# Gate of batches 0 and 1 inside the last expert unit, the barriers behind it taken out, the scan's last chunks beside the gated stage

### What is the reference?

```python
x = x + tanh(g_xattn[0]) * ssm0(ctx, layernorm(x))      # scan over L, times silu(z), z = layernorm(x)
x = x + tanh(g_ffn[0])   * experts(layernorm(x))        # 2 of 8: gelu(x @ w1 + b1) @ w2 + b2, weighted
x = x + tanh(g_xattn[1]) * ssm1(ctx, layernorm(x))      # y1 = scan; y1 * silu(z), z = layernorm(x)
x = x + tanh(g_ffn[1])   * (fwht(silu(n @ W1.T) * (n @ W3.T)) @ W2.T)   # n = layernorm(x)
# ssm: state = state * exp(d_t * A) + (d_t * u_t) * B_t ;  y_t = sum_n state * C_t
```

### What was edited?

Both barriers are removed. The last expert unit is written out: the moments of batches 0 and 1 are taken in expert units 9 to 11, their layer norm is applied by ScalarE as one activation with scale and bias once the last up tile is done, and their turns, products and additions (the additions now on GpSimd) are put between the unit's 8 down tiles, in the order given. The last four chunks of the scan (124 to 127) and the second turns of batch 1 move into unit 0 of the gated stage. Batch 2's gate is spread over unit 0, batch 3's stands in units 2 and 3, and the eight gated units are unrolled. `w1g` and `w3g` are split by separate steps, and the buffers of the gate move (`gz`, `gx`, `gs`, `y1b`). The diff is cut to its core:

```diff
+    gz = v(pool, 0, TT * L, "p (t d) -> p t d", t=TT)
+    y1b = [v(*((bcf, 2048) if b == 1 else (pool, TT * L)), ET * L, "p (e t) -> p e t", e=ET) for b in range(NB)]
+    gs = b2b
+    gx = v(ptf, 0, 3 * L, "p (s d) -> p s d", s=3)
...
+        def y1_load(b):
+            if b == 0:
+                sp.wait_ge(up_done, 8 * NB * NG + CR_UP)
+            elif b == 1:
+                sp.wait_ge(bx1_done, STEPS - NCH // 2)
+            else:
+                sp.wait_ge(g_added, TT * b)
+            sp.wait_ge(y1_out, 16 * ET * (b + 1))
+            sp.dma_start(y1b[b], d["y1"][ET * b:ET * b + ET].rearrange("e p t -> p e t")).then_inc(y1_in[b], 16)
...
+        in_weights(0)
+        y1_load(0)
+        in_weights3(0)
+        y1_load(1)
+        out_weights(0)
+        in_weights(1)
+        in_weights3(1)
+        y1_load(2)
         y1_store(NB * ET - 1)
-        sp.wait_ge(y1_out, 16 * NB * ET)
-        end_phase(sp, 2)
...
+        def gate_bank(i, use, by, count):
+            pe.wait_ge(*last_use[i])
+            last_use[i] = by, count
+            use_bank[use] = bank[i]
+            return bank[i]
+        def turn_gz(b, q, i):
+            bk = gate_bank(i, ("gz", b, q), g_z, TT * b + q + 1)
+            pe.wait_ge(gz_norm, TT * b + TT)
+            for t in range(TT):
+                last = nc.tensor.transpose(bk[:, t * P:t * P + P], gz[:, t, q * P:q * P + P], ident[:, :])
+            last.then_inc(g_zturned, 1)
+        def turn_gx(b, t, i):
+            bk = gate_bank(i, ("gx", b, t), g_xT, TT * b + t + 1)
+            pe.wait_ge(gx_norm, TT * b + t + 1)
+            turn(bk, gx[:, (TT * b + t) % 3, :], g_xturned)
...
+        def expert_down(w, n):
...
-        end_phase(pe, 2)
...
+        def up(w, n, m):
...
+            if w in (0, NG) and f == 0 and m == 0:
+                pe.wait_ge(g_xT, TT * (HB * hf + g + 1))
...
+                if 8 * w + n < 2:
...
+                else:
+                    pe.wait_ge(c_full, 8 * w + n - 1)
+            wt = (w1g, w3g)[m]
+            for kd in range(KD):
+                last = mm3(bank[2 * m + f % 2][:, :], [wt[:, a, kd, f * P:f * P + P] for a in range(2)],
+                           [xT1[:, HB * hf + g, a, kd, :] for a in range(2)], kd == 0, kd == KD - 1)
+            if m == 1:
+                last.then_inc(c_up, 1)
...
+        def down(w, n):
...
+            if t == 0:
+                pe.wait_ge(c_lo, 8 * w + 4 * g + FT)
...
+            elif n == 1:
+                pe.wait_ge(y_out_ready, NB * ET)
+            else:
+                pe.wait_ge(scan1_done, STEPS)
...
+        sum_chunk(122)
+        turn_gz(0, 0, 0)
+        turn_gz(0, 1, 1)
+        turn_gz(0, 2, 0)
+        turn_gz(0, 3, 1)
+        expert_down(LAST, 0)
+        expert_down(LAST, 1)
+        expert_down(LAST, 2)
+        turn_gz(1, 0, 0)
+        expert_down(LAST, 3)
+        turn_gz(1, 1, 1)
+        turn_gz(1, 2, 0)
+        expert_down(LAST, 4)
+        turn_gz(1, 3, 1)
+        expert_down(LAST, 5)
+        turn_gx(0, 0, 0)
+        turn_gx(0, 1, 1)
+        expert_down(LAST, 6)
+        expert_down(LAST, 7)
+        turn_gx(0, 2, 0)
+        turn_gx(0, 3, 1)
+        sum_chunk(123)
+        up(0, 0, 0)
+        up(0, 0, 1)
+        up(0, 1, 0)
+        up(0, 1, 1)
+        turn_gx(1, 0, 4)
+        up(0, 2, 0)
+        turn_gx(1, 1, 4)
+        up(0, 2, 1)
+        sum_chunk(124)
+        sum_chunk(125)
+        up(0, 3, 0)
+        up(0, 3, 1)
+        turn_gx(1, 2, 4)
+        turn_gx(1, 3, 4)
+        up(0, 4, 0)
+        up(0, 4, 1)
+        sum_chunk(126)
+        turn_gz(2, 0, 4)
+        up(0, 5, 0)
+        up(0, 5, 1)
+        up(0, 6, 0)
+        up(0, 6, 1)
+        turn_gz(2, 1, 4)
+        up(0, 7, 0)
+        up(0, 7, 1)
+        sum_chunk(127)
+        down(0, 0)
+        down(0, 1)
+        down(0, 2)
+        down(0, 3)
+        turn_gz(2, 2, 7)
+        down(0, 4)
+        down(0, 5)
+        down(0, 6)
+        down(0, 7)
+        turn_gz(2, 3, 7)
+        for w in range(1, 2 * NG):
+            for n in range(2 * FT):
+                for m in range(2):
+                    up(w, n, m)
+                if w == 2 and n >= FT:
+                    turn_gz(3, n - FT, 7)
+                if w in (1, 3) and n >= FT:
+                    turn_gx(2 + w // 2, n - FT, 7)
+            for n in range(2 * TT):
+                down(w, n)
...
+        def norm_gz(b, t):
+            act.wait_ge(gz_inv, b + 1)
+            if b:
+                act.wait_ge(g_zturned, TT * b)
+            else:
+                act.wait_ge(up_done, 8 * NB * NG + CR_UP)
+            A(gz[:, t, :], xt_of(b, t), ACT.Identity, bias=gsz[:, b % HB, t:t + 1], scale=grz[:, b % HB, t:t + 1]).then_inc(gz_norm, 1)
...
+        def silu_gz(b, q):
+            n = TT * b + q
+            act.wait_ge(g_zturned, n + 1)
+            if n >= 2:
+                act.wait_ge(g_gated, n - 1)
+            else:
+                act.wait_ge(b2_used, 2 * NB * NG)
+            A(gs[:, n % 2, :], use_bank[("gz", b, q)][:, :], ACT.Silu).then_inc(g_z, 1)
...
+        def norm_gx(b, t):
+            n = TT * b + t
...
+            A(gx[:, n % 3, :], xt_of(b, t), ACT.Identity, bias=gsh[:, t:t + 1], scale=grs[:, t:t + 1]).then_inc(gx_norm, 1)
+        def hi_gx(b, t):
+            act.wait_ge(g_xturned, TT * b + t + 1)
...
+            o = t * P
+            A(xT1[:, b, 0, :, o:o + P], use_bank[("gx", b, t)][:, :].rearrange("p (k t) -> p k t", k=KD), ACT.Copy).then_inc(g_xhi, 1)
...
+        def up_out(w, k):
+            g, f, n = k // FT, k % FT, 8 * w + k
+            act.wait_ge(c_up, n + 1)
...
+            A(sg[:, f % 2, :], bank[f % 2][:, :], ACT.Silu, scale=1 / (S_X * S_W)).then_inc(c_sg, 1)
...
+            act.wait_ge(c_full, n + 1)
+            A(hT[:, 0, g, f, :], h32[:, f % 2], ACT.Copy).then_inc(c_hi, 1)
...
+        split_hi(cw_in, 16, w1g[:, 0], stage, up_done, 8 * NB * NG + CR_UP, w1_hi)
+        norm_gz(0, 0)
+        norm_gz(0, 1)
+        norm_gz(0, 2)
+        norm_gz(0, 3)
+        silu_gz(0, 0)
+        silu_gz(0, 1)
+        silu_gz(0, 2)
+        silu_gz(0, 3)
+        norm_gz(1, 0)
+        exps(124)
+        norm_gz(1, 1)
+        norm_gz(1, 2)
+        norm_gz(1, 3)
+        silu_gz(1, 0)
+        hi_weights3(0)
+        silu_gz(1, 1)
+        std_x(0)
+        silu_gz(1, 2)
+        silu_gz(1, 3)
+        norm_gx(0, 0)
+        norm_gx(0, 1)
+        norm_gx(0, 2)
+        hi_gx(0, 0)
+        hi_gx(0, 1)
+        exps(125)
+        exps(126)
+        norm_gx(0, 3)
+        hi_gx(0, 2)
+        hi_gx(0, 3)
+        std_x(1)
+        exps(127)
+        up_out(0, 0)
+        norm_gx(1, 0)
+        norm_gx(1, 1)
+        hi_gx(1, 0)
+        up_out(0, 1)
+        hi_gx(1, 1)
+        norm_gx(1, 2)
+        up_out(0, 2)
+        norm_gx(1, 3)
+        hi_gx(1, 2)
+        up_out(0, 3)
+        hi_gx(1, 3)
+        std_z(2)
+        norm_gz(2, 0)
+        norm_gz(2, 1)
+        norm_gz(2, 2)
+        norm_gz(2, 3)
+        up_out(0, 4)
+        up_out(0, 5)
+        silu_gz(2, 0)
+        up_out(0, 6)
+        silu_gz(2, 1)
+        up_out(0, 7)
         copy_y(NB * ET - 1)
...
+        def moments_gate(b, to, done):
+            for t in range(TT):
+                ins = V.bn_stats(bnst[:, t, :], xt_of(b, t))
...
+        def moments_z(b):
+            dve.wait_ge(evac_done, 8 * NB * NG // 2 * (b // HB + 1) + CR_EV)
...
+            moments_gate(b, gmz[:, b % HB], gz_stats)
...
+        def gate_y(b, q):
+            n = TT * b + q
+            dve.wait_ge(g_z, n + 1)
+            if q == 0:
+                dve.wait_ge(y1_in[b], 16)
+            V.scalar_tensor_tensor(out=y1b[b][:, :, q * P:q * P + P], in0=gs[:, n % 2, :].rearrange("p (e t) -> p e t", e=ET), scalar=gates[:, 1:2],
+                                   in1=y1b[b][:, :, q * P:q * P + P], op0=ALU.mult, op1=ALU.mult).then_inc(g_gated, 1)
...
+        def moments_x(b):
+            dve.wait_ge(g_added, TT * b + TT)
...
+            moments_gate(b, gmv, gx_stats)
...
+        def lo_gx(b, t):
+            dve.wait_ge(g_xhi, TT * b + t + 1)
+            o = t * P
+            V.tensor_tensor(xT1[:, b, 1, :, o:o + P], use_bank[("gx", b, t)][:, :].rearrange("p (k t) -> p k t", k=KD), xT1[:, b, 0, :, o:o + P],
+                            ALU.subtract).then_inc(g_xT, 1)
...
+                        if w == STATS_Z[0] and c == STATS_Z[1]:
+                            moments_z(0)
+                            moments_z(1)
+                        if w == INV_Z and c == STATS_Z[1]:
+                            invert_z(0)
+                            invert_z(1)
...
+        w = NB * NG - 1
+        for c in range(FT):
+            m = NCH * w + c
...
+            scan(m)
+        def full(w, k):
+            g, f, n = k // FT, k % FT, 8 * w + k
...
+            V.scalar_tensor_tensor(out=h32[:, f % 2], in0=bank[2 + f % 2][:, :], scalar=S_H / (S_X * S_W), in1=sg[:, f % 2, :],
```

(322 more changed lines are left out.)

189 lines of the change are left out of this document (58 added, 131 removed).

### Where does the old version spend its time?

One profiled execution on the slowest core, in us unless ns is written; L12 is line 12 of the kernel. 1 busy time (PEld: TensorE's weight loads), 2 busy tenths in 40 slices (PEclk: granted clock), 3 DMA queues, 4 the chain that ended last, 5 costly groups with the idle time before them and its releaser, 6 DMA issues. The chain is left out here.

```text
span 2057.3 us, 26522 instructions
## 1 busy us (share of the span) xinstructions
PE 1879.9 (91%) x10322; PEld 1131.5 (55%) x10322; DVE 1446.2 (70%) x1385; ACT 1056.2 (51%) x1428; POOL 852.0 (41%) x398
## 2 busy tenths in 40 slices
PE   3998998898989389999999999999929999999999
PEld 1777777776878245555555555555524444444444
DVE  3677776776776389999999999999974444523333
ACT  3776785776675355555555555555433232321222
POOL 1679579568668044555555555555500000000000
PEclk8999998998999599999999999999969999999999
DMA  5113314313312541152217112511022121031111
GB/s 165 66 45 123 110 35 133 124 45 95 104 43 73 196 182 57 57 194 93 78 56 277 57 59 82 219 57 57 26 87 82 62 82 42 19 103 62 61 61 41
DMA packets 92576, 185.69 MB, mean 90 GB/s; under 512 B 10994, under 2 KB 27634, under 8 KB 88370
## 3 DMA queue, kind: packets, MB, share of 16 engines
q1 hardware_dynamic: 92466, 184.20, 25.6%
HBM read 152.32 MB, written 31.85 MB: 90 GB/s over the span
## 5 line engine op out<-in xcount | busy, mean ns | idle before, releaser
L761 PE MATMUL ps<-pool 128*128 128x512 f16 x3840 | 856.5, 381 | 25.2 <-DMA pool<-xT 19.7
L761 PEld LDWEIGHTS ps<-pool 128*128 128x128 f16 x3840 | 377.0, 98 | 453.6 <-issue 27.4
L1753 POOL TENSOR_TENSOR sc<-sc,bc 128x1024 f32<-128x1024 f32 x128 | 301.9, 2358 | 378.0 <-DVE pool L1531 255.3
L1679 POOL TENSOR_TENSOR sc<-sc,bc 128x1024 f32<-128x1024 f32 x128 | 316.1, 2474 | 173.1 <-DVE sc L1349 172.7
L1349 DVE TENSOR_TENSOR_SCAN sc<-sc,ps 128x1024 f32<-128x1024 f32 x128 | 291.5, 2280 | 83.6 <-PE ps L676 73.7
L656 PEld LDWEIGHTS ps<-bc,x_sb 128*128 128x128 f32 x2048 | 260.0, 203 | 65.8 <-issue 47.7
L1513 DVE TENSOR_TENSOR_SCAN sc<-sc,ps 128x1024 f32<-128x1024 f32 x128 | 292.1, 2282 | 4.7 <-issue 0.4
L656 PE MATMUL ps<-bc,x_sb 128*128 128x128 f32 x2048 | 271.5, 289 | 10.3 <-DVE sc L1349 9.1
L1160 ACT ACTIVATE sc<-pt,negA 128x511 f32<-128x511 f32 x256 | 163.7, 710 | 168.4 <-DVE sc L1513 151.0
L1032 ACT ACTIVATE sc<-x_sb,negA 128x511 f32<-128x511 f32 x256 | 169.9, 713 | 82.6 <-DVE sc L1349 82.2
L1506 DVE TENSOR_TENSOR ps<-pt,bc 128x1024 f32<-128x1024 f32 x128 | 184.5, 1441 | 18.0 <-DMA bc<-bc 14.3
(11 more groups left out here) (144 smaller groups left out, 1971.2 us busy)
## 6 DMA issues: line engine op xcount, KB each, us to landing
pool<-in_w SPq DMA_DIRECT2D x33, 1024.0 KB, 5.4
bc<-bc SPq DMA_DIRECT2D x32, 1024.0 KB, 9.7
bc<-bc SPq DMA_DIRECT2D x32, 512.0 KB, 4.4
pool<-in_W1T SPq DMA_DIRECT2D x9, 1024.0 KB, 7.5
bc<-in_W3T SPq DMA_DIRECT2D x9, 1024.0 KB, 9.6
pt<-prep SPq DMA_DIRECT2D x16, 512.0 KB, 6.3
pool<-w2h SPq DMA_DIRECT2D x16, 512.0 KB, 4.8
pool<-in_inw SPq DMA_DIRECT2D x8, 512.0 KB, 3.7
```

Of the source, the lines that this page charges most:

```text
L761: ins = mm(out, wt[a], tok[b], start=(first and m == 0), stop=(last_k and m == 2))
L1679: G.tensor_tensor(h0[:, m % NH, :, :], h0[:, m % NH, :, :], cb0[:, NS * c:NS * c + NS, :], ALU.mult).then_inc(c_done, 1)
L1753: ins = G.tensor_tensor(h, h, bc[:, 1, NS * c:NS * c + NS, :], ALU.mult)
```

### How fast was the old version?

| | before |
|---|---|
| time, median of 3 runs | 2058.33 us (2058.17 to 2059.66) |
| profiled execution, its own time | 2059.11 us |
| its span in the profile | 2057.3 us |
| PE busy | 1879.9 us (91%) |
| PE weight load busy | 1131.5 us (55%) |
| DVE busy | 1446.2 us (70%) |
| ACT busy | 1056.2 us (51%) |
| POOL busy | 852.0 us (41%) |

### What was expected?

TensorE was taken to set the end on both sides; 58.6 us between the stages less 8.3 us of remaining work bounded the gain at about 50 us; less 15 us of new waits, 35 us: 2023 us, range 2013 to 2037.

### Faster or slower?

New time over old: 0.9873, so faster.

The kernel after takes 2032.48 us, median of 4 runs (2028.9 to 2032.93), against 2058.25 us before; the ratio is 0.9873, 95% interval 0.9856 to 0.989. It is faster by 25.8 us where 35 us were forecast; the time lies inside the stated range.

What follows compares the result with a forecast made beforehand.

Steps and rivals of the forecast that it cites:

- The main cause: Between expert and gated stage: TensorE mostly waits for 58.6 us while engines work the gate in turns; the change removes that.
- the term of 15 us for new waits: Taken off the 50 us: about 5 us before the first turn, 3 in expert units, 7 in gated unit 0.
- The bound: Upper bound of the gain: 58.6 us between stages less 8.3 us of remaining transposes on TensorE, about 50 us.
- Moments in the expert units: Batches 0 and 1's moments fall into expert units where VectorE has under 4 us to spare in 60: about 3 us.
- Gated units 1 to 3: Later gated units: claimed to stay bound by TensorE, with unrolling giving next to nothing; no new waits counted.
- The first turn: After the last up tile: ScalarE's hidden copy, weight split and four scaled tiles leave TensorE idle about 5 us.
- Gated unit 0: Gated unit 0: TensorE waits some 7 us, above all before the second token group.
- a full VectorE queue: Gated unit 0: one in-order queue holds scan chunks, hidden tiles, batch 1's second norm, batch 2's moments; some 7 us.

### Why was the prediction right in kind and a third too large?

**The main cause was named rightly.** Before, 82.55 us passed between the last up tile of the expert stage and the first gated product, and TensorE was busy for 40.2 of them at a mean granted clock of 0.73; beside full work the same products, turns and sums take about 32.5 us (an estimate from their lengths elsewhere in that trace). After, 35.86 us pass, with 28.6 us of such work: 3.9 us of it, four turns and four sums, only moved into gated unit 0. The shorter stretch is where the whole gain, 25.8 us in the measured time and 27.0 us in the traces, comes from; everything else the change touches became slower.

**What shortened the stretch** was tried by undoing one part at a time. With the down tiles put ahead of the gate, so that they no longer fill its waits, the stretch was 15.9 us longer. With batch 1's second norm and turns put back ahead of the gated stage it was 12.4 us longer. With the moments of batches 0 and 1 put back into the last unit it was 5.5 us longer. Together 33.8 of 46.7 us, if they add up. The other 12.9 us were not tried by themselves: the barriers, the layer norm's move to ScalarE, the additions' move to GpSimd and the scan's last sums, which alone are 2.2 of the 3.9 us that moved. What a barrier cost is not shown; in the trace before, 1496.98 - 1490.24 = 6.7 us lay between the last down tile and the first moment, while the scan's last sums, their store and the barrier stood ahead of it. Unrolling the gated stage alone, on the kernel before, changed nothing (ratio 0.9995, 0.9986 to 1.0005).

**The step that failed is the term of 15 us for new waits; it came to 23.** The forecast took at most 50 us of gain, and off them 3 us of waits for the early moments, 5 for the first turn and 7 in gated unit 0. The bound was sound: with the waits below it gives 27.

- *Moments in the expert units: 3 us forecast, 7.1 us measured* (6.7 to 8.3 in the four kernels with the same expert text). The forecast took VectorE's slack over a whole unit. But both batches' moments came as one burst of 5.8 us, ahead of two evacuations that free TensorE's banks. The timeline of DVE after, in unit 9:

```profile
1196.88 2.44 DVE L1751 BATCH_NORM_STATS2 bnst<-x_sb 128x6 f32<-128x512 f32 x4
...
1199.85 2.47 DVE L1751 BATCH_NORM_STATS2 bnst<-x_sb 128x6 f32<-128x512 f32 x4
1202.35 0.38 DVE L1754 BATCH_NORM_AGGREGATE gmz<-bnst 128x2 f32<-128x6 f32 x4
1202.65 1.38 DVE L1832 SCALAR_TENSOR_TENSOR x_sb<-ps,coef,x_sb 128x512 f32<-128x512 f32 x2
```

  TensorE waits for 1202.65 and goes on at 1203.42, after 3.18 us. Then the product that follows takes 4.43 instead of 2.75 us, since the granted clock was down to 0.50, the lower of its two levels, from 1203.40 to 1205.50 us; the windows of after show it as a mean (granted clock behind the POOL column):

```profile
1197.00:1200.00 3.00, 3.00 (x17) 1.50 (x15) 2.86 (x9) 1.33 (x2) 2.30 (x2) 1.00 0.00 0
...
1204.00:1208.00 4.00, 4.00 (x15) 1.64 (x13) 3.91 (x4) 0.43 (x1) 2.62 (x2) 0.65 0.02 4
```

  With the moments one at a time between the scans the expert units took 4.9 us less, so it was the burst and not the work.

- *A part of these 7.1 us that the forecast did not have: ScalarE's tables.* In unit 10 the roots of two variances stand ahead of the exponentials, with a table load before them and one behind. The other units have one load there, as unit 11 at 1284.61, so the roots add one load and themselves, 1.28 + 0.48 = about 1.8 us. ACT and DVE after:

```profile
1235.29 1.28 ACT L1274 ACT_TABLE_LOAD   x1
...
1236.58 0.48 ACT L1274 ACTIVATE grz<-gmz,epsc 128x4 f32<-128x4 f32 x2
1237.09 1.28 ACT L1288 ACT_TABLE_LOAD   x1
...
1238.38 6.23 ACT L1288 ACTIVATE sc<-pt,negA 128x511 f32<-128x511 f32 x10
...
1239.75 2.29 DVE L1741 TENSOR_TENSOR_SCAN sc<-sc,ps 128x1024 f32<-128x1024 f32 x1 [1.75 <-ACT sc L1288]
1241.95 1.39 DVE L1832 SCALAR_TENSOR_TENSOR x_sb<-ps,coef,x_sb 128x512 f32<-128x512 f32 x2
...
1284.61 1.28 ACT L1288 ACT_TABLE_LOAD   x1
```

  The scan waits 1.75 us for ScalarE, the evacuation behind it comes late, and TensorE waits 1.14 us. The Trainium skill, "ScalarE: Activation LUTs", section "Table sets: the hidden batching unit", says that functions of different sets cost a load at every switch and should be grouped; the trace agrees, at 1.28 us for a load.

- *Gated units 1 to 3: nothing forecast, 2.4 us measured.* The layer norm's scaling moved from VectorE to ScalarE, and there it stands, between a root and a hidden tile. The root and its two loads are not new: before has them in unit 1 as well, with the scaling of 1.92 us on VectorE (1630.07), and TensorE waits nowhere in units 1 to 3. Before, unit 1, ACT:

```profile
1625.42 1.28 ACT L1150 ACT_TABLE_LOAD   x1
...
1629.64 1.28 ACT L1250 ACT_TABLE_LOAD   x1
```

  After, unit 1, ACT, DVE and PE:

```profile
1601.07 1.52 ACT L1370 ACTIVATE pt<-x_sb,gsh,grs 128x512 f32<-128x512 f32 x2 [0.65 <-DVE gsh L1796]
...
1602.61 1.28 ACT L1400 ACT_TABLE_LOAD   x1
1603.90 0.60 ACT L1400 ACTIVATE bc<-ps 128x512 f32<-128x512 f32 x1
1604.53 0.69 DVE L1894 SCALAR_TENSOR_TENSOR pool<-ps,bc 128x512 f32<-128x512 f32 x1 [3.50 <-ACT bc L1400]
...
1605.28 2.76 PE L802 MATMUL ps<-bc,pool 128*128 128x512 f16 x12 [0.37 <-DVE pool L1894]
```

  ScalarE waits 0.65 us for the scaling's operand, scales for 1.52 us, loads for 1.28 us, and only then comes the silu for which VectorE and then TensorE wait. Units 1 to 3 lose 0.5 to 1.3 us each, most in unit 2, where the scaling takes 2.93 us.

- *The first turn: about 5 us forecast, 6.1 measured* (the first down tile starts 1483.62 - (1474.01 + 0.87) = 8.7 us behind the last up tile's sum, less 2.6 for another sum and four turns). The wait was named rightly: TensorE stood idle for 4.6 us up to ScalarE's fourth scaled tile. The other 1.5 are clock: the four turns took 3.3 instead of 1.8 us, at a granted clock of 0.53. Another 1.2 us were lost just ahead of the first gated product, 0.92 of them in one wait.

- *Gated unit 0: 7 us forecast, 6.3 measured* (74.16 - 63.92 = 10.2 us less 3.9 for four turns and four sums), at the place named, the second token group. The cause, a full VectorE queue, was wrong in the main, so that the size came out is in part luck: with batch 2's moments behind batch 1's second turns unit 0 took only 0.9 us less, and VectorE then stood idle for 2.21 us ahead of the subtraction that TensorE waits for. The two waits, 1.41 and 2.83 us, are for ScalarE's copy and VectorE's subtraction, first between two turns in one bank, then between the last turn and the product that reads it; the product behind them took 1.7 us more, at a lower clock. A second bank, or turns further ahead of that product, was not tried.

**Taking the moments early gained nothing as it was done.** It bought 5.5 us at the first turn and cost 7.1 us in the expert units; with the moments in the last unit the four stretches sum to 1.5 us less, which is no clear difference. Spread out one at a time they are worth having: the four stretches sum to 950.4 us against 953.5 with the moments in the last unit, and the kernel took 2024.23 us.

### What carries over to other kernels?

Count slack at the place where an instruction is put, not over the stage: a queue that is busy 56.27 of 60 us could take eight instructions of 0.67 us one at a time, over three units, and not 5.8 us in one piece ahead of what frees a bank. When a stage with a chain through several engines is taken apart, ask of each part what it buys and what it pays: here the fill and the moved second half paid, the early moments did not, and the unrolling did nothing. Price a root on ScalarE by the table loads that it adds where it is put: one in expert unit 10, none in the gated units, where it stood before as well.

### What did the runs show of the hardware that was not expected?

VectorE and GpSimd slowed each other. The split of 128x2048 took 2.29 us on VectorE in the expert stage, and 4.25 us in the gap, where GpSimd's multiplications ran up to 1479.48 us, the last of them for 3.34 instead of 2.36 us. With the moments in the last unit the split came when GpSimd stood idle and took 2.28 us, with a higher DMA share (1.02 from 1472 to 1474 us, against 0.57 from 1477 to 1480 us after), so it was not the DMA. The timeline of POOL and DVE after, of DVE with the moments in the last unit, and groups of after, 1474 to 1510 us (line, engine, names, shapes, count, busy us, mean ns):

```profile
1473.83 5.65 POOL L2084 TENSOR_TENSOR sc<-sc,bc 128x1024 f32<-128x1024 f32 x2 [4.53 <-DVE pool L1824]
...
1477.39 4.25 DVE L1746 SCALAR_TENSOR_TENSOR pool<-pool 128x2048 f16<-128x2048 f32 x1
```

```profile
1472.85 2.28 DVE L1745 SCALAR_TENSOR_TENSOR pool<-pool 128x2048 f16<-128x2048 f32 x1
```

```profile
L1779 DVE SCALAR_TENSOR_TENSOR pool<-sc,gates,pool 128x512 f32<-128x512 f32 x4 | 4.9, 1235 | 0.6 <-ACT sc L1359 0.5
...
L1779 DVE SCALAR_TENSOR_TENSOR bc<-sc,gates,bc 128x512 f32<-128x512 f32 x4 | 3.0, 746 | 0.5 <-ACT sc L1359 0.5
```

The gate's products on the same shapes took 1.24 us beside GpSimd's additions and 0.75 us where those ran later; the additions 1.61 and 1.27 us. The Trainium skill, "GPSIMD Engine Reference", section "1. Specifications", says that the two share interfaces and contend when a VectorE instruction reads two inputs from SBUF; these do, and the trace agrees.

A wait of TensorE can cost more than itself. In the expert units and in gated unit 0, waits of 2.8 to 3.2 us were each followed by a product of 4.06 to 5.30 us instead of 2.75, on the same code in different executions, and so was one of 1.93 us two microseconds behind another of 1.41 (4.41 us). It is no rule for every wait: with batch 1's second half ahead, a wait of 2.13 us in gated unit 0 was followed by a product of 2.75 us. PE of that kernel:

```profile
1546.73 0.63 PE L848 MATMUL ps<-ident,pool 128*128 128x128 f32 x4 [2.13 <-ACT pool L1350]
1547.19 2.75 PE L802 MATMUL ps<-bc,pool 128*128 128x512 f16 x12
```

Behind single waits of 1.1 to 1.4 us products, sums and turns took at most 0.1 us more than beside full work. So each wait of 2.8 to 3.2 us here was paid with another 1.3 to 2.6 us, which a forecast has to add.
